# Rotary embedding of queries and keys: evacuate by ScalarE, multiply by the cosine on GpSimd

### What does this kernel compute?

```python
q = split_heads(x @ wq.T); k = split_heads(x @ wk.T); v = split_heads(x @ wv.T)
def rope(x):                       # x_even, x_odd: features 0::2 and 1::2
    rot_even = x_even * cos - x_odd * sin
    rot_odd  = x_even * sin + x_odd * cos
scores = rope(q) @ rope(k).T / sqrt(16)      # causal mask, softmax, @ v, @ wo.T
```

### What does the change do?

ScalarE copies each projected pair of banks for queries and keys from PSUM to SBUF (`qk_raw`); VectorE shuffles from that copy; GpSimd multiplies it by the cosine. TensorE waits for the copy, not for the cosine multiply, before it uses the banks again. VectorE makes the masked key copies of all four groups, and a single buffer `k_rot` takes the place of two. `softmax(0)` comes ahead of the rotation of the last keys.

```diff
@@ -179,9 +179,10 @@
         vm = view(region_h, DC * NTOK, DC, IMGS, 3 * T)
         h2 = view(region_h, 0, HC, NTOK)
 
+        qk_raw = [view(region_r, 0, DC, GT), view(region_r, 576, DC, GT)]
         qk_swap = [view(region_r, 1152, DC, GT), view(region_r, 4032, DC, GT)]
         qk_cos = [view(region_r, 1728, DC, GT), view(region_r, 2304, DC, GT)]
-        k_rot = [view(region_r, 0, DC, GT), view(region_r, 2880, DC, GT)]
+        k_rot = view(region_r, 2880, DC, GT)
         sm = [view(region_x, DC * 2 * NTOK + H * T * i, H, T) for i in range(2)]
         pr = [view(region_x, DC * 2 * NTOK + H * T * (2 + i), H, T) for i in range(2)]
         on = [view(region_r, 3456 + 256 * i, H, DK) for i in range(2)]
@@ -421,33 +422,29 @@
             def images(ap):
                 return ap.rearrange("p c (i t) -> p (c i) t", t=T)
 
-            def rotate_start(i):
-
-                g, a = divmod(i, 2)
-                bank = wide[:, 2 * a:2 * a + 2, 0:GT]
-                dve.wait_ge(S["qkv_ps"], 3 * g + QKV_ORDER[g].index(a) + 1)
-                if i >= 2:
-                    dve.wait_ge(S["rope"], i - 1)
-                inc(dve.stream_shuffle(qk_swap[i % 2], bank, [x ^ 1 for x in range(32)]), "qk_swapped")
-                inc(tt(qk_cos[i % 2].rearrange("p c (i t) -> p c i t", t=T), bank.rearrange("p c (i t) -> p c i t", t=T),
-                       cos_t.unsqueeze(1).unsqueeze(1).broadcast_to([P, 2, GI, T]), ALU.mult), "qk_cos")
-
-            def rotate_end(i):
-                g, a = divmod(i, 2)
-                dve.wait_ge(S["qk_swapped"], i + 1)
-                step(tt(images(qk_swap[i % 2]), images(qk_swap[i % 2]), sin_t.unsqueeze(1).broadcast_to([P, 2 * GI, T]), ALU.mult))
-                dve.wait_ge(S["qk_cos"], i + 1)
-                if a and g >= 2:
-                    dve.wait_ge(S["rope_k"], 2 * (g - 1))
-                inc(tt(k_rot[g % 2] if a else qT[:, :, g * GT:(g + 1) * GT], qk_swap[i % 2], qk_cos[i % 2], ALU.add), "rope")
-
-            for i in range(2 * G):
-                rotate_start(i)
-                rotate_end(i)
-            softmax(0)
+            for g in range(G):
+                cols = slice(g * GT, (g + 1) * GT)
+                for a in range(2):
+                    i = 2 * g + a
+                    if i == 2 * G - 1:
+                        softmax(0)
+                    dve.wait_ge(S["qk_raw"], i + 1)
+                    if i >= 2:
+                        dve.wait_ge(S["rope"], i - 1)
+                    n = inc(dve.stream_shuffle(qk_swap[i % 2], qk_raw[i % 2], [x ^ 1 for x in range(32)]), "qk_swapped")
+                    dve.wait_ge(S["qk_swapped"], n)
+                    step(tt(images(qk_swap[i % 2]), images(qk_swap[i % 2]), sin_t.unsqueeze(1).broadcast_to([P, 2 * GI, T]), ALU.mult))
+                    dve.wait_ge(S["qk_cos"], i + 1)
+                    if a == 0:
+                        inc(tt(qT[:, :, cols], qk_swap[i % 2], qk_cos[i % 2], ALU.add), "rope")
+                    else:
+                        if g:
+                            dve.wait_ge(S["rope_k"], 2 * g)
+                        n = inc(tt(k_rot, qk_swap[i % 2], qk_cos[i % 2], ALU.add), "rope")
+                        dve.wait_ge(S["rope"], n)
+                        for j in range(2):
+                            inc(ts(k2[:, :, j, cols], k_rot, k_mask[:, j:j + 1], None, ALU.mult), "rope_k")
             dve.wait_ge(S["rope"], 2 * G)
-            for j in range(2):
-                inc(ts(k2[:, :, j, (G - 1) * GT:], k_rot[(G - 1) % 2], k_mask[:, j:j + 1], None, ALU.mult), "rope_l")
             inc(dve.tensor_copy(q4[:, :, :].rearrange("p c (i t) -> p c i t", t=Q0),
                                 qT[:, :, :].rearrange("p c (i t) -> p c i t", t=T)[:, :, :, 0:Q0]), "q4_ok")
@@ -788,7 +785,7 @@
                         pe.wait_ge(S["ssm_sb"], 4)
                         pe.wait_ge(S["lam_sb"], 1)
                     elif a < 2:
-                        pe.wait_ge(S["qk_cos"], 2 * g + a - 1)
+                        pe.wait_ge(S["qk_raw"], 2 * g + a - 1)
                     else:
                         pe.wait_ge(S["v_mask"], g)
                     for c in range(DC):
@@ -805,13 +802,10 @@
 
                 if quad is None:
                     pe.wait_ge(S["q4_ok"], 1)
-                    pe.wait_ge(S["rope_k"], 2 * (G - 1))
                 else:
-                    pe.wait_ge(S["rope_k"], 2 * min(4 * quad // GI + 1, G - 1))
-                    if 4 * quad // GI == G - 1:
-                        pe.wait_ge(S["rope_l"], 2)
+                    pe.wait_ge(S["rope_k"], 2 * (4 * quad // GI + 1))
                 if n == 0:
-                    pe.wait_ge(S["qk_cos"], 2 * G)
+                    pe.wait_ge(S["qk_raw"], 2 * G)
                 else:
                     pe.wait_ge(S["sc_sm"], 2 * n)
                 if tiles_before(n - 2):
@@ -1215,11 +1209,6 @@
                 inc(act.activation(cf[:, c, :], wide[:, 2 + c, 0:D], ACT.Copy), "ssm_sb")
 
 
-            def masked_keys(g):
-                act.wait_ge(S["rope"], 2 * g + 2)
-                for j in range(2):
-                    inc(act.activation(k2[:, :, j, g * GT:(g + 1) * GT], k_rot[g % 2], ACT.Copy, scale=k_mask[:, j:j + 1]), "rope_k")
-
             tr = ln_evacuate(0)
             done = n = 0
             while done < TILES_OF_GROUP[0]:
@@ -1231,10 +1220,14 @@
                     while a == 2 and g + 1 < G and done < TILES_OF_GROUP[g + 1]:
                         next(tr)
                         done += 1
-                    if a == 1 and g:
-                        masked_keys(g - 1)
-                    if a == 2:
-                        act.wait_ge(S["qkv_ps"], n + 1)
+                    act.wait_ge(S["qkv_ps"], n + 1)
+                    if a < 2:
+                        i = 2 * g + a
+                        if i >= 2:
+                            act.wait_ge(S["qk_cos"], i - 1)
+                            act.wait_ge(S["qk_swapped"], i - 1)
+                        inc(act.activation(qk_raw[i % 2], wide[:, 2 * a:2 * a + 2, 0:GT], ACT.Copy), "qk_raw")
+                    else:
                         v4 = rows_pair[:, :, 0:GT].rearrange("p c (i t) -> p c i t", t=T)
                         for r in range(4):
                             act.activation(vm4[:, :, g, 32 * r:32 * r + 32].rearrange("p c (i t) -> p c i t", t=Q0),
@@ -1488,6 +1481,14 @@
             mix_matrix(1, mix_down[:, :, :, :], "xm_down")
             deviations(0, [2, 3])
 
+            for i in range(2 * G):
+                pool.wait_ge(S["qk_raw"], i + 1)
+                if i >= 2:
+                    pool.wait_ge(S["rope"], i - 1)
+                inc(pool.tensor_tensor(qk_cos[i % 2].rearrange("p c (i t) -> p (c i) t", t=T),
+                                       qk_raw[i % 2].rearrange("p c (i t) -> p (c i) t", t=T),
+                                       cos_t.unsqueeze(1).broadcast_to([P, 2 * GI, T]), ALU.mult), "qk_cos")
+
             def bias_stage(k, out, lo, weights, z):
 
                 n = inc(pool.tensor_tensor(zb_prod[:, 0:lo], weights, z.unsqueeze(2).broadcast_to([P, lo, 2, 2]), ALU.mult), "bf_bias")
```

More of the change, by code:

```diff
@@ L286, in vit_tower @@
             dve pool
-            tok_ps tok_h ln_mv up_mv ln_rstd qk_swapped rope hb_ok ln_x lnq_x ln_ps ln_t qkv_ps qk_raw qk_cos rope_k rope_l v_mask
+            tok_ps tok_h ln_mv up_mv ln_rstd qk_swapped rope hb_ok ln_x lnq_x ln_ps ln_t qkv_ps qk_raw qk_cos rope_k v_mask
             sc_ps sc_sm sm_sub sm_exp vt_ps vt_sb pt_ps pt_sb o_ps o_on ot_ps ot_sb
```

### What did one profiled run look like?

The page is one execution under the profiler, slowest core; times in us unless marked ns, Lnnn a source line. Parts: engine busy times, 40 slices in busy tenths (PEclk is TensorE's granted clock), DMA queues, the critical chain, the costliest instruction groups (busy, mean ns, idle before and its releaser), DMA issues.

```text
span 299.3 us, 5482 instructions
## 1 busy us (share of the span) xinstructions
PE 257.7 (86%) x2152; PEld 201.7 (67%) x2152; DVE 186.9 (62%) x379; ACT 135.0 (45%) x256; POOL 82.2 (27%) x129
## 2 busy tenths in 40 slices
PE   3799999977998977986989647769968999999996
PEld 3588777755876855765767547548735657788885
DVE  0266798769799948578399999797796800001111
ACT  1012439764676664496885312565261364430000
POOL 1049200000000211055823754865143480000000
PEclk9999999996899979997999999979999999999999
DMA  7998002510000000000007300000392000001111
GB/s 181 404 405 278 6 0 50 173 53 14 2 4 4 3 2 0 0 2 1 1 0 142 112 28 1 2 0 0 64 120 97 0 2 0 1 0 37 39 48 35
DMA packets 10340, 17.31 MB, mean 58 GB/s; under 512 B 1868, under 2 KB 7500, under 8 KB 9804
## 3 DMA queue, kind: packets, MB, share of 16 engines
q1 hardware_dynamic: 10316, 16.97, 19.8%
HBM read 13.69 MB, written 1.18 MB: 50 GB/s over the span
## 4 chain that ended last, share of the span: by engine, by line
PE 57%; DVE 20%; ACT 9%; issue 4%; POOL 4%; DMA 3%; SPq 1%; ACTq 0%; DVEq 0%; POOLq 0%
PE rows L1176 10%; PE wide L1154 9%; PE wide L997 4%; PE turn L748 4%; PE wide L797 3%; DMA region_x<-in_x 3%; PE rows L1080 3%; PE rows L748 3%; PE rows L797 2%; PE rows L842 2%; DVE inv_rows L512 2%; PE wide L830 2%; PE wide L924 2%; POOL w_qkv L1543 2%; DVE region_x L543 2%
## 5 line engine op out<-in xcount | busy, mean ns | idle before, releaser
L652 DVE TENSOR_TENSOR u<-rows,h 128x256 f32<-128x256 f32 x9 | 3.8, 425 | 53.9 <-PE rows L1176 53.9
L1463 POOL TENSOR_SCALAR rs<-mv 128x2 f32<-128x2 f32 (+2 forms) x15 | 4.4, 294 | 109.8 <-DVE mv L343 109.4
L1186 ACT ACTIVATE u<-h,shift,rstd 128x256 f32<-128x256 f32 x36 | 19.3, 592 | 32.3 <-POOL shift L1469 32.3
L1154 PE MATMUL wide<-xT,w_up 128*128 128x320 f32 (+1 forms) x96 | 32.9, 487 | 0.6 <-ACT xT L1193 0.6
L1176 PE MATMUL rows<-region_e,region_h 128*128 128x256 f32 x144 | 31.2, 379 | 0.0
L1176 PEld LDWEIGHTS rows<-region_e,region_h 128*128 128x128 f32 x144 | 27.4, 190 | 3.8
L997 PE MATMUL wide<-xT,region_v 128*128 128x288 f32 x88 | 24.4, 424 | 1.4 <-DVE region_r L506 0.8
L1154 PEld LDWEIGHTS wide<-xT,w_up 128*128 128x128 f32 x96 | 17.7, 190 | 10.6 <-issue 5.3
L1426 ACT ACTIVATE region_h<-wide,up_bias 128x512 f32<-128x512 f32 (+1 forms) x16 | 11.8, 739 | 21.5 <-PE wide L1154 21.5
L997 PEld LDWEIGHTS wide<-xT,region_v 128*128 128x128 f32 x88 | 17.1, 200 | 6.5 <-issue 1.5
L748 PE MATMUL rows<-region_w,region_x 128*128 128x256 f32 x60 | 15.8, 422 | 5.7 <-DMA region_w<-in_w_tok 4.7
(11 more groups left out here) (204 smaller groups left out, 574.3 us busy)
## 6 DMA issues: line engine op xcount, KB each, us to landing
region_x<-in_x SPq DMA_DIRECT2D x9, 384.0 KB, 10.8
out<-u SPq DMA_DIRECT2D x9, 128.0 KB, 1.7
region_e<-in_w_exp SPq DMA_DIRECT2D x1, 1028.0 KB
w_up<-in_w SPq DMA_DIRECT2D x1, 1024.0 KB, 9.5
region_e<-in_w SPq DMA_DIRECT2D x1, 1024.0 KB, 10.5
region_e<-in_ssm SPq DMA_DIRECT2D x1, 1024.0 KB
region_x<-region_e SPq DMA_DIRECT2D x8, 128.0 KB, 3.2
region_e<-in_w_con SPq DMA_DIRECT2D x1, 1024.0 KB, 5.2
```

What stands on the lines that cost most here:

```text
L1154: ins = mm(bank, w_up[:, k, m * P:m * P + P], xT[:, k, t0 + q * size:t0 + (q + 1) * size], start=k == 0, stop=k == DC - 1)
L1186: inc(act.activation(u[:, j, :], h[:, j, :], ACT.Identity, bias=shift[:, j:j + 1], scale=rstd[:, j:j + 1]), "lnq_x" if s == 1 else "ln_x")
```

### What were the times without the change?

| | before |
|---|---|
| median of the timed runs | 300.75 us |
| profiled execution | 301.44 us, span 299.3 us |
| PE busy in the span | 257.7 us (86%) |
| VectorE (DVE) busy | 186.9 us (62%) |
| ScalarE (ACT) busy | 135.0 us (45%) |
| GpSimd (POOL) busy | 82.2 us (27%) |
| 42.50 to 66.10 us: PE, DVE, ACT, POOL busy | 21.23, 18.85, 17.88, 0.00 of 23.60 us |
| 66.10 to 93.30 us: PE, DVE, ACT, POOL busy | 24.27, 24.65, 15.45, 0.00 of 27.20 us |

### What was predicted before the run?

It took TensorE as nearly gapless in the projections, the seam after them as decisive, and TensorE and VectorE as nearly full afterwards, so the slip stays: 300.75 + 1.1 = 301.9 us, range 300.5 to 303.4.

### Did it help?

Change in run time: +1.2%.

The changed kernel takes 304.97 us (median of four runs, 304.21 to 305.38), the kernel before beside it 300.94 (300.36 to 301.44): slower by 1.2%, ratio 1.0118, 95% interval 1.0074 to 1.0164. All 21 runs of the changed kernel on record lie between 302.78 and 307.26 us, median 304.70. The forecast was 301.9 us, at most 303.4. The profiled execution took 305.81 us, its span is 303.5, against 299.3.

The account below looks back on a forecast made before the run.

Parts of the forecast that it names:

- VectorE's load as about the same: VectorE, 38 to 65 us: eight cosine multiplies leave, six masked key copies come, so its load hardly changes.
- GpSimd's multiplies as free for VectorE as long as their results come in time: GpSimd, 38 to 65 us: idle before, it takes the cosine multiplies; results up to twice as late as 1.38 us still suffice.
- started softmax 0 at 67.2 us: VectorE after the last key projection: it idles until the first scores at about 67.2 us, then does softmax 0 until 69.6.
- softmax, rotation, masks and copy: VectorE after the first scores: 2.3 us softmax 0, then 2.1 + 0.94 + 0.28, ending the query copy near 72.9 to 73.0.
- the third scores wait for the query copy: TensorE's score matmuls that started at 72.16 us wait for the query copy and slip by 0.8 to 0.9 us.
- some tenths for a longer stretch at the lower clock: Around the slipped score matmuls: a longer stretch at the lower clock may add some tenths of a microsecond.
- The way to the other side: Softmax 0 ahead and banks freed sooner run TensorE 0.5 us earlier, later slack absorbs the slip: 300.4 us; faster 0.12.

### Why was the prediction wrong?

The forecast was 301.9 us, a rise of 1.1; measured were 304.97, a rise of 4.0 by the medians and 3.6 by the ratio. It had the right place, the step between the last key projection and the third scores (`scores(2)`, which wait for the query copy `q4`), and the right direction, and about a quarter of the size.

**The main cause.** GpSimd's cosine multiplies read SBUF while VectorE wants to run its multiplies and adds with two SBUF inputs, and its masks. VectorE stood still for 7.0 us between 38 and 76 us (9.7 + 5.3 + 4.9 us busy in place of 6.1 + 3.0 + 3.8 when GpSimd wrote zeros instead), so it now ends last and puts off the third scores by 3.21 us (75.37 against 72.16). This alone is enough for the whole slip: with softmax 0 put back behind the last key rotation, and GpSimd's multiplies kept, the third scores were still 3.28 us late. The second cause is softmax 0, put ahead of the last key rotation, which pushes rotation, masks and query copy behind it. It shows where VectorE isn't held up: with GpSimd's reads alone taken out the third scores started 1.55 us late. The two overlap and don't add up. With both taken out the third scores start 0.30 us late (72.46) and the kernel takes 301.76 us, 0.44% above the kernel before in place of 1.18%.

**The forecast took VectorE's load as about the same, and GpSimd's multiplies as free for VectorE as long as their results come in time: wrong, the first step that failed.** The load was counted in the durations of operations that had the SBUF to themselves. By VectorE's busy time in the whole kernel, in which neighbouring operations that overlap by a tenth of a microsecond are counted once, the cosine multiplies that left were worth 4.3 us (189.7 with them on VectorE and GpSimd idle, 185.4 with GpSimd writing zeros), the masks brought 2.8 (189.7 against 186.9 before) and the standing still 6.9 (192.3 against 185.4). That is 5.4 us more, where VectorE had 4.5 us of waits in the stretch. Of these 2.6 are left, nearly all before 50 us, and the other 1.9 were used up: the query copy ends 5.4 - 1.9 = 3.5 us later, at 74.48 in place of 70.98. That GpSimd's result comes in time was right, but was the wrong question: its running is what costs. With the cosine multiply back on VectorE and GpSimd idle the query copy ended at 72.86 us, with GpSimd's help at 74.48. The Trainium skill, on the page "SBUF — State Buffer", section "Who interferes with whom", says that a VectorE instruction with two SBUF inputs contends with a GpSimd instruction that reads SBUF, but not with one that only writes, and that the later one blocks until the first is done. By that rule, the traces agree where they test it: a sine multiply issued at 66.01 us under a GpSimd multiply that ended at 67.27 ended at 67.89, the cosine multiply from PSUM kept 742 ns beside a running GpSimd, and under GpSimd's writes of zeros the sine multiplies took 758 ns.

**The forecast started softmax 0 at 67.2 us, when its scores are there: wrong by 1.4 us.** The scores were there at 66.80, but softmax 0 started at 68.60, behind a query rotation that had been held up. Without GpSimd's reads it started at 66.93. From there the sum was right: softmax, rotation, masks and copy took 5.9 us, forecast 5.7, and the copy ended at 74.48 in place of 72.95.

**The forecast had the third scores wait for the query copy: half right, 0.8 us missed.** They also wait until softmax 1 has read their banks, and its two mask adds (0.8 us) stand behind the copy on VectorE. Before, that wait was hidden. 0.85 forecast, 1.5 from the late start and 0.8 from this wait make the measured 3.2.

**The forecast added some tenths for a longer stretch at the lower clock: right at the seam, too small in all.** TensorE's clock was at its lower level until 81.2 us in place of 77, and the slip went from 3.2 to 3.6 us. The stages behind it made 4.2 of it. How much a slip grows there isn't steady. The kernel before with only softmax 0 moved ahead of the second half of the last rotation had its third scores 0.82 us late, and took 304.06 us against 300.10 (ratio 1.0089; two of its seven runs took 300.86 and 301.26): its profiled execution lost 2.6 us of 3.5 in two later stages, where 16 matmuls, for instance, took 3.47 us in place of 1.97 at a granted clock of 0.55 in place of 1.00.

**The way to the other side**, an earlier TensorE stream and slack that takes up the slip, came about in its first half only: the first scores started at 65.93 us in place of 66.30, and from the second scores on each step stays late. Slack that takes up a slip does exist. The kernel before with eight GpSimd multiplies added, which hold VectorE up for 4.7 us, took 301.02 us against 300.86, since VectorE's waits took them up. And with GpSimd writing zeros the profiled execution stood 2.3 us behind at 81 us and 0.1 us behind at 167 us, until a stretch at a granted clock of 0.50 (222 to 227 us) brought it to 1.8.

**What stays open.** The shares of the two causes in the time. Taken out singly, GpSimd's reads left 1.15% (0.48 to 1.82) and the order 0.9% (0.54 to 1.25) of loss, and the order alone added to the kernel before brought 0.89% (0.48 to 1.30); the intervals overlap with each other and with the 1.18% of the whole. The rows part them up to the third scores, the times only as a pair. Not tried was why the clock dips in later stages fall where they do, and where the 1.3 us lie that the runs without both causes still show.

### What carries over to other kernels?

Before an elementwise operation is moved from VectorE to GpSimd, count what VectorE runs beside it. Here the sine multiplies, the adds and the key masks, which read their data from SBUF, were held up while GpSimd multiplied from SBUF: multiplies of 5.9 us went and 7.0 us of standing still came. VectorE's multiply and its shuffle that read PSUM kept their lengths (742 ns, and 798 against 801), and so did its multiplies and adds from SBUF beside a GpSimd that only wrote (758 ns). VectorE's waits are the slack for it: where it had them, 4.7 us of standing still cost next to nothing. And where an operation is moved in an in-order queue, follow every wait of the consumer, those for banks too: the third scores waited for the softmax adds behind the copy as much as for the copy.

### What did the runs show that was not expected?

- The operation that was moved is one that GpSimd did not hold up: the cosine multiply from PSUM kept its 742 ns beside a GpSimd multiply. The sine multiplies and adds that stayed on VectorE are the ones that were held up (750 to 1209 ns, 758 to 1319).
- A hold does not show as a wait: VectorE's standing still is in its busy time (192.3 us against 185.4 with GpSimd writing zeros), and only the lengths of its operations give it away.
- One long pause of TensorE cost less than two short ones: after 4.5 us at a stretch the fourth scores started at 79.66 us, after 2.2 and 2.1 us with work at the lower clock in between at 80.79, though the third scores started together (75.44 and 75.37). The clock was back near 78.2 us in the first case and near 81.2 in the second.
- A slip of under 1 us at one point came with up to 4 us in the time of the whole kernel (median 304.06 against 300.10, with two of seven runs near 301), in the profiled execution through stretches at the lower clock in stages that had not been touched. Single profiles of this kernel therefore can't be compared by their spans to better than about 2 us; starts of the same step can.
